# Two GpSimd accumulators for the softmax sums, and the last stage's units in batch order

### Which function is being tuned?

```python
ada = _silu(c) @ Wada + bada
shift_msa, scale_msa, gate_msa, shift_mlp, scale_mlp, gate_mlp = jnp.split(ada, 6, axis=-1)
h = _ln(x) * (1.0 + scale_msa) + shift_msa
q, k, v = ((h @ W + b).reshape(B, L, H, DH) for W, b in ((Wq, bq), (Wk, bk), (Wv, bv)))
A = softmax(scale * einsum('blhe,bshe->bhls', q, k))
out = einsum('bhls,bshd->blhd', A, v).reshape(B, L, H * DH)
x = x + gate_msa * (out @ Wo + bo)
h2 = _ln(x) * (1.0 + scale_mlp) + shift_mlp
m = gelu(h2 @ W1 + b1) @ W2 + b2
return x + gate_mlp * m
```

### What does the change do?

GpSimd has two accumulators, used by turns; in all heads but the last it adds eleven tiles (0, 1, 3, 4, 6, 7, 9, 10, 12, 13, 14), in the last eight. TensorE takes the other tiles, with six groups a head and nine in the last, and the accumulator's group moves from step 1 to step 4 of the next head. The second accumulator lies in the tile of the gates, which are stored to DRAM before the heads and loaded again in the last head. Stage 3 takes batch 0's four units first; its loops are written out. In the last head the second half of the first unit's rows is loaded before x, VectorE adds the bias after normalising them, ScalarE splits them at steps 2 and 6 (2 and 4 before), and the projection begins at step 7. The slots of the ring are dealt out anew: normed rows in slot 0 (2 before) and the modulated rows in slot 1 (3 before).

```diff
-POOL_TILES = [0, 1, 3, 4, 6, 7, 9, 10, 12, 13]
+ACC_STEP = 4
-STEPS_SPLIT, STEP_PROJECT, STEP_ROOT, STEP_TRANSPOSE = (2, 4), 6, 10, 15
+STEPS_SPLIT, STEP_PROJECT, STEP_TRANSPOSE = (2, 6), 7, 15
+def pool_tiles(g):
+    return [0, 1, 3, 4, 6, 7, 9, 10] + ([12, 13, 14] if g < G - 1 else [])
...
+            if g and t == ACC_STEP:
+                groups.append((g - 1, ND - 1))
...
-        psum_acc = view(work, 3584, L)
-        SLOT_XC1, SLOT_OTF, SLOT_XN3, SLOT_HTF3 = range(RING)
+        SLOT_XN3, SLOT_HTF3, SLOT_XC1, SLOT_OTF = range(RING)
+        psum_acc = [gate[:].rearrange("p w b d -> p (w b d)"), view(work, 3584, L)]
+        UNITS = [(b, c) for b in range(B) for c in range(CPB)]
...
+            sp.wait_ge(mod_ok, ADA)
+            sp.wait_ge(gateb_ok, 2 * B)
+            sp.dma_start(gate_dram, gate[0:1, :, :, :]).then_inc(gate_out, 16)
...
             load_first_oT(0)
             store_head(G - 2, 0)
+            load_first_oT(1)
             sp.wait_ge(sums_out[1], 16 * sums_before(SUMS_END, 1))
             heads_stored(G - 1)
-            load_x(0, 0, xc, xc_in)
-            load_first_oT(1)
+            load_unit_x(0)
+            sp.wait_ge(den_mm, START + G - 1)
+            sp.dma_start(psum_acc[0], gate_dram.broadcast_to((P, 2 * B * D))).then_inc(gate_in, 16)
...
+            sp.wait_ge(b_mm, G * FILLS)
+            load_rec(*UNITS[1], [rec1[:, k, :] for k in range(KC)])
             sp.wait_ge(pv_mm, START + G * NT)
-            sp.wait_ge(add_ok, START + G * (NADD * HALVES))
-            load_oT(1, 0)
-            load_x(1, 0, xc, xc_in)
+            load_oT(*UNITS[1])
+            load_unit_x(1)
             store_head(G - 1, 1)
-            heads_stored(G)
             load_sums(G - 1)
             store_rec(G - 1)
-            sp.wait_ge(rec_out, 16 * G)
-            load_rec(1, 0, rec)
...
-                pool.wait_ge(den_mm, START + g)
+                if g == 0:
+                    pool.wait_ge(gate_out, 16)
+                elif g > 1:
+                    pool.wait_ge(den_mm, START + g - 1)
+                acc = psum_acc[g % 2]
...
+                if n == 0:
+                    dve.wait_ge(gate_in, 16)
...
-            dve.wait_ge(xc_in[0], 16)
-            for t in range(TT):
-                nc.vector.tensor_tensor(xc[0][:, t, :], xc[0][:, t, :], gate_b[:, 0, 0, :], ALU.add).then_inc(xg_ok, 1)
             for half in range(2):
                 normalise_first(half)
                 oT_rest(0, (2 * half, 2 * half + 1))
+            dve.wait_ge(xc_in[0], 16)
+            for t in range(TT):
+                nc.vector.tensor_tensor(xc[0][:, t, :], xc[0][:, t, :], gate_b[:, 0, 0, :], ALU.add).then_inc(xg_ok, 1)
...
-            with pe.Fori(0, CPB - 1) as c:
-                for b in range(2):
-                    stage3(c, b, True)
-            stage3(CPB - 1, 0, True)
-            stage3(CPB - 1, 1, False)
+            for n in range(NCHUNK):
+                stage3(n)
```

More of the change, by code:

```diff
@@ L45 @@
 M_ROW = 3 * DH
-POOL_TILES = [0, 1, 3, 4, 6, 7, 9, 10, 12, 13]
-PE_TILES = [t for t in range(NT) if t not in POOL_TILES]
-NADD = len(POOL_TILES) - 1
-ND = len(PE_TILES) + 1
+ACC_STEP = 4
 HALVES = 2
@@ L62, with pe_tiles, groups_of, adds_before @@
 MAX_PIECES = 4
+def pool_tiles(g):
+    return [0, 1, 3, 4, 6, 7, 9, 10] + ([12, 13, 14] if g < G - 1 else [])
+def pe_tiles(g):
+    return [t for t in range(NT) if t not in pool_tiles(g)]
+def groups_of(g):
+    return len(pe_tiles(g)) + 1
+def adds_before(g, k=0):
+    return HALVES * (g * (len(pool_tiles(0)) - 1) + k)
+ND = groups_of(0)
+ND_MOST = groups_of(G - 1)
 def bank_table():
@@ L100, in bank_table @@
                         uses["max"][r] = use("M", now + until["M"][r], banks)
[L101 to L104, removed]
+            owner = g if t else g - 1
+            groups = [(owner, pe_tiles(owner).index((t - 1) % NT))] if owner >= 0 and (t - 1) % NT in pe_tiles(owner) else []
+            if g and t == ACC_STEP:
+                groups.append((g - 1, ND - 1))
+            for n, (o, d) in enumerate(groups):
+                uses["sums"].append((o, d, *use("D", now + until["D"] + 2 * n, range(2, 3) if tail else banks)))
             now += step + group * len(groups)
@@ L107, in bank_table @@
         heads.append(steps)
-    end = [(d, *use("D", now, range(2, 3))) for d in (PE_TILES.index(NT - 1), ND - 1)]
+    end = [(G - 1, d, *use("D", now, range(2, 3))) for d in (ND_MOST - 2, ND_MOST - 1)]
     return heads, end
 USES, USES_END = bank_table()
-assert NT - 1 in PE_TILES
+assert NT - 1 in pe_tiles(0)
+LAST_SUM = [max(use[4] for steps in [*USES, [{"sums": USES_END}]] for uses in steps for use in uses["sums"] if use[0] == g)
+            for g in range(G)]
 def block_kernel(nc, x, cT, wq, wk, wv, wo, w1, w2, wada, bqT, bkT, b1T, badaT, bada, bv, bo, b2, out):
@@ L164, in block_kernel @@
         rec0 = view(acts_r, 8192, KC, CH).bitcast(F32)
+        rec1 = view(acts_r, 10240, KC, CH).bitcast(F32)
         assert (G - 1) % HI_BUF == 1 and (G - 1) % TWO == 1 and (G - 2) % HI_BUF == 0
@@ L187, in block_kernel @@
         rec = [view(work, at, CH) for at in (2560, 3072, 4608, 5120)]
-        assert STEP_ROOT in POOL_TILES
-        assert not any(NT - RING + s in POOL_TILES for s in (SLOT_XN3, SLOT_HTF3))
+        assert not any(NT - RING + s in pool_tiles(G - 1) for s in range(RING))
         tmp3 = sb("tmp3", [P, 2, D])
@@ L199, in block_kernel @@
         minus_r = sb("minus_r", [P, P], F32R)
-        sums_c = sb("sums_c", [P, ND, NT])
+        sums_c = sb("sums_c", [P, ND_MOST, NT])
         den_c = sb("den_c", [P, NT])
@@ L278, in block_kernel @@
         den_mm = sem("den_mm")
+        gate_out = sem("gate_out")
+        gate_in = sem("gate_in")
         o_raw = sem("o_raw")
@@ L317, in block_kernel @@
                         *v_out, *o_out]
-        SUMS_END = USES[G - 1][0]["sums"][0][3]
+        SUMS_END = USES[G - 1][0]["sums"][0][4]
         def sums_buffer(n):
@@ L510, in load_sums @@
             def load_sums(g):
-                done = (USES[g + 1][1]["sums"] if g + 1 < G else USES_END)[-1][3]
+                done = LAST_SUM[g]
                 for b in range(2):
                     sp.wait_ge(sums_out[b], 16 * sums_before(done + 1, b))
-                sp.dma_start(sums_c[:], sums_dram[g * ND:(g + 1) * ND, :].rearrange("n (p x) -> p n x", x=NT)).then_inc(sums_in, 16)
+                sp.dma_start(sums_c[:, 0:groups_of(g), :],
+                             sums_dram[g * ND:g * ND + groups_of(g), :].rearrange("n (p x) -> p n x", x=NT)).then_inc(sums_in, 16)
             def store_rec(g):
@@ L587, in load_oT, with load_unit_x @@
                 sp.dma_start(oTf, rows_oT(b, c)).then_inc(oT_in, 16)
+            def load_unit_x(n):
+                b, c = UNITS[n]
+                sp.dma_start(xc[n % 2], x[b, c * CH:(c + 1) * CH, :].rearrange("(t p) d -> p t d", p=P)).then_inc(xc_in[n % 2], 16)
             def load_first_oT(half):
@@ L628, in _, with stage3 @@
-            load_rec(1, 0, rec)
-            def stage3(c, b, more):
-                n = c * 2 + b
-                if more:
+            def stage3(n):
+                if n + 2 < NCHUNK:
+                    if UNITS[n + 2] == (1, 0):
+                        heads_stored(G)
+                        sp.wait_ge(rec_out, 16 * G)
                     sp.wait_ge(oT_hi, (n + 2) * KC)
                     sp.wait_ge(oT_lo, (n + 2) * KC)
-                    load_oT(b, c + 1)
-                    load_rec(b, c + 1, rec)
+                    load_oT(*UNITS[n + 2])
+                    load_rec(*UNITS[n + 2], rec)
+                b, c = UNITS[n]
@@ L637, in stage3 @@
                 sp.wait_ge(y_ok, START + (n + 1) * TT)
[L638 to L643, removed]
-                for b in range(2):
-                    stage3(c, b, True)
-            stage3(CPB - 1, 0, False)
+                sp.dma_start(out[b, c * CH:(c + 1) * CH, :].rearrange("(t p) d -> p t d", p=P), xc[n % 2]).then_inc(y_out[n % 2], 16)
@@ L647, in _ @@
+                if n + 2 < NCHUNK:
+                    sp.wait_ge(y_out[n % 2], n // 2 * 16 + 16)
+                    load_unit_x(n + 2)
+            for n in range(NCHUNK - 1):
+                stage3(n)
+            b, c = UNITS[NCHUNK - 1]
             for t in range(TT):
                 sp.wait_ge(y_ok, START + (NCHUNK - 1) * TT + t + 1)
-                sp.dma_start(out[1, (CPB - 1) * CH + t * P:(CPB - 1) * CH + (t + 1) * P, :], xc[1][:, t, :]).then_inc(y_out[1], 16)
+                sp.dma_start(out[b, c * CH + t * P:c * CH + (t + 1) * P, :], xc[1][:, t, :]).then_inc(y_out[1], 16)
@@ L678, in _, with sum_probs @@
             pool.wait_ge(w2_lo, 2)
-            def sum_probs(g, between={}):
-                pool.wait_ge(den_mm, START + g)
[L683 to L686, removed]
+            def sum_probs(g):
+                if g == 0:
[3 more added lines that the diff above has]
+                acc = psum_acc[g % 2]
```

(131 more changed lines are left out.)

13 lines of the change are left out of this document (6 added, 7 removed).

### Where does the old version spend its time?

How to read it: one execution, slowest core, us unless ns; L and a number is a source line. 1 busy time by engine, 2 the same in 40 slices (tenths; PEclk the granted TensorE clock), 3 DMA queues, 4 the chain that set the end, 5 groups by cost and what they waited for, 6 DMA issues and landing times.

```text
span 2465.3 us, 49885 instructions
## 1 busy us (share of the span) xinstructions
PE 2385.3 (97%) x19544; PEld 1349.5 (55%) x19544; DVE 1728.7 (70%) x2866; ACT 1420.6 (58%) x2622; POOL 1517.2 (62%) x718
## 2 busy tenths in 40 slices
PE   6999889999999999999999999999999879999998
PEld 4788663444444444444444444444444448888887
DVE  4444567888888888888788888887887236665653
ACT  3233225777777777777777777777777442222221
POOL 0000106888888888888788878887888443323320
PEclk9999999999999999999999999999999889999999
DMA  8655571422332233323332233223322123222200
GB/s 275 202 180 187 141 184 45 86 59 60 88 83 62 59 85 76 64 55 68 74 75 55 60 77 80 55 59 77 82 55 54 47 60 91 79 68 68 68 35 35
DMA packets 212631, 210.39 MB, mean 85 GB/s; under 512 B 120064, under 2 KB 152832, under 8 KB 203008
## 3 DMA queue, kind: packets, MB, share of 16 engines
q1 hardware_dynamic: 209904, 205.59, 32.2%
q10 hardware_dynamic: 2512, 1.86, 0.3%
HBM read 146.30 MB, written 60.82 MB: 84 GB/s over the span
## 4 chain that ended last, share of the span: by engine, by line
PE 89%; DVE 4%; DMA 3%; ACT 2%; issue 2%; SPq 1%; POOL 0%; ACTq 0%; POOLq 0%
PE ps L1357 20%; PE ps L1226 19%; PE ps L1323 10%; PE ps L1335 10%; PE ps L1348 8%; PE ps L1466 7%; PE ps L1337 6%; PE ps L1339 4%; PE ps L1344 3%; DVE part_max L1059 2%; PE ps L1235 1%; ACT work L827 1%; DMA acts_r<-k_hi 1%; PE ps L1266 1%; DMA work<-in_x 1%
## 5 line engine op out<-in xcount | busy, mean ns | idle before, releaser
L693 POOL TENSOR_TENSOR work<-work 128x1024 f32<-128x1024 f32 x576 | 1350.8, 2405 | 319.3 <-PE ps L1348 203.5
L1059 DVE TENSOR_REDUCE part_max<-ps 128x1 f32<-128x512 f32 x1984 | 1231.4, 682 | 293.0 <-PE ps L1323 293.0
L849 ACT ACTIVATE work<-ps 128x512 f32<-128x512 f32 x2048 | 1057.8, 603 | 339.5 <-PE ps L1344 317.4
L1357 PE MATMUL ps<-work 128*32 128x512 f32 x4096 | 550.4, 610 | 0.1
L1323 PE MATMUL ps<-acts_r 32*128 32x512 f32 x1344 | 417.4, 472 | 3.4 <-DVE part_max L1059 1.1
L1226 PE MATMUL ps<-acts_r,weights_r 128*128 128x512 f32 x1536 | 380.9, 398 | 5.1 <-DVE acts_r L979 3.8
L1226 PEld LDWEIGHTS ps<-acts_r,weights_r 128*128 128x128 f32 x1536 | 291.5, 191 | 70.1 <-issue 6.8
L1335 PEld LDWEIGHTS ps<-acts_r 32*128 32x128 f32 x1408 | 145.2, 184 | 319.9 <-DVE part_max L1059 174.3
L1335 PE MATMUL ps<-acts_r 32*128 32x512 f32 x1408 | 295.1, 468 | 17.1 <-ACT work L849 7.9
L1337 PE MATMUL ps<-acts_r 32*128 32x512 f32 x1408 | 256.0, 394 | 0.0
L1323 PEld LDWEIGHTS ps<-acts_r 32*128 32x128 f32 x1344 | 180.7, 183 | 115.3 <-DVE part_max L1059 99.7
(11 more groups left out here) (88 smaller groups left out, 2529.0 us busy)
## 6 DMA issues: line engine op xcount, KB each, us to landing
acts_r<-k_hi SPq DMA_DIRECT2D x130, 256.0 KB, 4.7
acts_r<-k_lo SPq DMA_DIRECT2D x129, 256.0 KB, 4.7
work<-in_x SPq DMA_DIRECT2D x16, 1024.0 KB, 5.4
q_hi<-work SPq DMA_DIRECT2D x32, 256.0 KB, 2.6
q_lo<-work SPq DMA_DIRECT2D x32, 256.0 KB, 3.3
k_hi<-work SPq DMA_DIRECT2D x32, 256.0 KB, 2.5
k_lo<-work SPq DMA_DIRECT2D x32, 256.0 KB, 3.2
v_rows<-work SPq DMA_DIRECT2D x32, 256.0 KB, 2.0
```

Source lines behind the costliest of these rows:

```text
L693: nc.gpsimd.tensor_tensor(psum_acc[:, at], first, prob[:, t % RING, at], ALU.add).then_inc(add_ok, 1)
L849: nc.scalar.activation(prob[:, t % RING, j * CH:(j + 1) * CH], ps[:, bank, :], ACT.Exp, scale=SCALE).then_inc(exp_ok, 1)
L1059: nc.vector.tensor_reduce(part_max[:, r * TT + q // NQ, q % NQ:q % NQ + 1], ps[:, bank, :], AX.X, ALU.max).then_inc(a_max, 1)
L1357: mm = nc.tensor.matmul(ps[j * DH:(j + 1) * DH, O_BANK, :], v_sb[g % TWO][:, t, :], prob[:, t % RING, j * CH:(j + 1) * CH], start=(t == 0) ...
```

### How long did it take before?

| | before |
|---|---|
| median of three runs | 2466.97 us |
| the profiled execution's own time | 2467.13 us |
| its span in the trace | 2465.3 us |
| busy: TensorE matmul / VectorE / ScalarE / GpSimd | 2385.3 / 1728.7 / 1420.6 / 1517.2 us |
| chain that ended last | TensorE 89%, VectorE 4%, DMA 3% |
| sum groups on TensorE (L1348) | 1792 matmuls, 8 a group, 224 groups, 237.2 us busy |
| adds on GpSimd (L693) | 576, 1350.8 us busy |
| from 900 to 1400 us: TensorE / VectorE / ScalarE / GpSimd busy | 498.9 / 407.4 / 379.2 / 426.8 us |

### Faster or slower?

The kernel now needs 1.6% less time.

The changed kernel takes 2426.31 us (median; 2424.87 to 2428.97) against 2467.04 us before: 40.7 us less, ratio 0.9835 with an interval of 0.9818 to 0.9852. The profiled execution took 2428.97 us, its span is 2427.2 us. It is the slowest of four, so what is read from its trace is up to 2.7 us longer than the median run.

The account below looks back on a forecast made before the run. The prediction took TensorE to bound the attention. Its terms, 27 for the moved tile - 2 for the last head's groups + 17 for the last head + 11 for the hand-over = 53 us, gave 2467 - 53 = 2414 us, range 2401 to 2431.

Parts of the forecast that it names:

- The main cause: In 31 heads, moving tile 14 from TensorE's groups to GpSimd takes 31 x 0.86 = 27 us off the path.
- The step that failed: In the heads after the change: a head takes 48.7 us, with plain steps of 2.72 us and 0.86 us a group.
- The second accumulator was said to make the eleven tiles possible: GpSimd's ten tiles, 46.8 us, fit a head of 48.7 us only because the second accumulator removes a 7.29 us wait.
- The feared stretch of GpSimd's adds: Rival in the heads: gapless adds stretch to 2.6 us, GpSimd needs 52 us a head, 2519 us; slower given 0.03.
- The last head was to give 17 us less 2: Last head: 17 us from idle time and clock together, with loads and splits reordered; two more groups give 2 us back.
- The hand-over was to give 11 us: Third stretch around the last head: second unit, now of the first batch, finds its reciprocals there; 11 us gained.

### Why the time fell by 41 us and not by 53

The prediction was 2414 us with a range of 2401 to 2431. The direction and the places were right; the sum was 12 us too high, and two of its reasons were wrong. Whole times below are medians; the lengths of a head, of the last head and of the hand-over are read from one trace each.

**The main cause holds, with its number.** TensorE bounds the heads, and a partial-sum group costs it 0.86 us. Moving tile 14 to GpSimd was to give 31 x 0.86 = 27 us. With GpSimd's share put back alone, from eleven tiles to ten, the kernel took 2453.4 us against 2426.3: 27.1 us, and a head grew from 49.11 to 50.0 us. This is two thirds of the whole gain of 40.7 us.

**The step that failed is the length of a head after the change.** The prediction counted groups, six at 0.86 us on top of 16 steps of 2.72 us, which is 48.7 us, and did not ask in which step they stand. (The same count for the kernel before gave 49.5 us where 49.74 was measured, so 0.2 us were missing before and after alike.) The change also moved the accumulator's group from step 1 of the next head to step 4. At step 0 ScalarE has, besides its exponentials, a head's output and a sum to copy and a transfer to issue, and it comes late into step 1: its exponentials there start 0.06 us behind TensorE's value matmuls, in the next step 0.43 us ahead. The group in step 1 had covered that; without it the step takes 2.98 us instead of 2.72. A head measured 49.11 us. With the group back at step 1 alone it was 48.84 us and the kernel took 2418.0 us, so the move cost 0.27 us a head, 8 us in all. This is the larger part of the 12 us that were missing. That ScalarE's lateness is the reason is read from the trace; the run shows that the group at step 1 covers it.

**The second accumulator was said to make the eleven tiles possible, and it does not.** The prediction added the 7.29 us that GpSimd waited to ten added tiles of 4.68 us, and found that too long for a head. But that wait was slack: ten tiles were done early and GpSimd stood until the group of the last head's sum was done, at step 1; and it was done with tile 1 just when the next one, tile 3, came, 5 us after tile 1. With GpSimd made to wait for that group as with one accumulator, at step 1, and eleven tiles, the kernel took 2419.4 us, a head 48.84 us, and the wait shrank to 1.7 us. The second accumulator brings nothing that can be measured (2419.4 against 2418.0 us); what it did allow is the group at step 4, which costs 8 us. The feared stretch of GpSimd's adds did not come: they kept 2.34 us a half add, 46.9 us of a head of 49.1.

**The last head was to give 17 us less 2 for its two more groups; it gave 10.7 in the profiled execution.** In two other kernels, whose last head is the same and only the hand-over differs, it gave 13.5. ScalarE's long stand at the split of the first unit's rows, behind the load of x, is gone: it waited 7.3 us there before and 2.3 us now. No run put the old order of the loads back, so how much of the gain is owed to it is not shown. What the prediction did not foresee is that VectorE's operations on these rows, with two inputs in SBUF, were held off by GpSimd's adds. GpSimd, now with hardly a gap from one head into the next, held the first multiply for 10.95 us, where the next took 0.68; with GpSimd's share put back to ten tiles, and so with a gap there, it took 1.26 us. The last remainders took 5.1 us in the profiled execution, and TensorE waited 5.1 us for them ahead of the first projection; in the two others they took 1.3 us, TensorE waited 0.8 us, and the last head was 74.8 us instead of 77.7. With GpSimd's adds of the last two heads cut to a few columns it was 72.5 us. So the hold is shown and its price is not: it is 5.2 us against one execution and 2.3 against two others, and with the accumulator's group back at step 1, the adds whole and the first multiply held for 6.3 us, the last head took 71.9 us. In the whole time it does not show either: with the short adds the kernel took 2424.3 us, 2.0 us less, within the spread. TensorE's granted clock, for 3.4 us at its lower level during the second projection there, took 1.6 us of this back. The Trainium skill, page "SBUF — State Buffer", section "SBUF: two separate sides", says that VectorE instructions with two SBUF inputs and GpSimd instructions take a shared port pair by an exclusive lock for a whole instruction. The trace agrees in that the multiply ended only after the adds had paused; but it was held over four more GpSimd instructions that began while it waited, and not over one.

**The hand-over was to give 11 us and gave 9.1, for another reason than was said.** The prediction held, as the description of the kernel before does, that the second unit, of batch 1, needed head 31's reciprocals, and that a unit of batch 0 in its place would be free of that. The unit of batch 1 did not need them either. The reference swaps the axes of heads and rows before it joins them (the listing at the top leaves this line out), so each head fills 128 whole rows, and that unit's 512 rows are made of heads 16 to 19; the kernel's load of the reciprocals reads just these four. The kernel merely asked for their reciprocals after the last head's had been made and stored, in one queue of transfers. The change also moved that load ahead of the last head's end. With the units interleaved as before and the early load kept, the kernel took 2427.2 us, no different; with the batch order kept and the load late, with VectorE's division for the last head ahead of the last stage as it was, 2434.4 us, and TensorE's wait for the second unit's remainders grew from 2.3 to 11.7 us. The order of the units is worth nothing, the early load and division 8 us. That 9.1 us came near the 11 forecast is luck: the early load, which brought them, was not in the prediction's reasoning.

### What carries over to other kernels?

When work is taken from the engine that bounds, look also at which step it leaves bare: a group of matmuls can hide another engine's late start, and moving one can cost time although its own stays the same. An idle wait of an engine with little slack is not to be added to its work until one has asked what it waits for next; run it with the wait left in before paying for a second buffer. And what data a unit needs is read from the addresses, not from the wait in front of it.

### What did the runs show of the hardware?

A VectorE multiply of 128 x 512 float32 with both inputs in SBUF, 0.68 us where no add was running, took 10.95 us when it was issued amid GpSimd adds that followed each other without a gap, and ended 0.6 us after they paused; in two other kernels with the same last head it took 10.7 and 10.6 us. The adds around it kept 2.34 us. Four later ones, between which VectorE's operations did get in, took 10.2 us together instead of 9.4. VectorE's maxima over PSUM, 64 a head, kept 0.68 us (0.682 us before, 0.683 us after) although GpSimd's busy share in the heads rose from 85% to 96%. Held time counts as busy in the profile: VectorE's busy time rose by 16 us with the same 2866 instructions, so a busy share is no proof of work.
